# First self-attention: first weights, rows and turns placed in the first cross-attention's last batches, v projected behind the first scores

## The edit

- A new object `Ready` holds, at the end of SBUF, one region of 2 times 4 batches of context. The first cross-attention uses it for its two context buffers; the first self-attention uses the same bytes for its first normalised rows, q, k and v weights and first turned rows.
- In the cross-attention, statistics of the first four groups are taken at batches 117 and 118, the reciprocal root at 118, q's and k's weights are loaded and the rows scaled (on VectorE) at batch 122, v's weight is loaded at 126, and the rows are turned (TensorE) and kept (ScalarE) at 126 and 127.
- The self-attention's stage opens with the projections of q and k. The first scores follow, then v's projection, and VectorE turns v after the first maximum. ScalarE scales the second set's rows after k is kept.

```diff
@@ -432,6 +432,46 @@
     def fetch_hi(self, sp, gate_hi, up_hi):
         for n, out, src in (("gate_hi", gate_hi, self.hi_out[0]), ("up_hi", up_hi, self.hi_out[1])):
             sp.do.dma_start(out, src).then_inc(*self.s.e_in.at(n))

+class Ready:

+    END = 229344
+
+    def __init__(self, nc, s, X, consts, mats):
+        ctx, w = KD * BPG * S, KD * D
+        region = self.END - 2 * ctx * 4
+        self.s, self.mats, self.free = s, mats, region - 448
+        self.limit = self.free
+        tile = nc.alloc_sbuf_tensor_at("ready", [P, 2 * ctx], F32, offset=region)
+        self.ctx_in = [tile[:, i * ctx:(i + 1) * ctx].rearrange("p (k b s) -> p k b s", k=KD, b=BPG) for i in range(2)]
+
+        def part(at, size, k):
+            return tile[:, at:at + size].rearrange("p (k c) -> p k c", k=k)
+
+        def small(name, shape):
+            at, self.free = self.free, self.free + -(-int(np.prod(shape[1:])) * 4 // 32) * 32
+            assert self.free <= region
+            return nc.alloc_sbuf_tensor_at(f"ln_{name}_s0", shape, F32, offset=at)
+
+        self.ln = LayerNorm(nc, None, s, "s0", X, consts, None, 0, on_act=True, tiles=small)
+        self.ln.xn.append(part(0, GPS * D, GPS))
+        self.w = {"q": part(GPS * D, w, KD), "k": part(GPS * D + w, w, KD), "v": part(ctx, w, KD)}
+        self.xT = part(ctx + w, KD * GPS * P, KD)
+
+    def load(self, sp, names):
+        for n in names:
+            sp.do.dma_start(self.w[n], self.mats[n]).then_inc(*self.s.w_in["s0", n].at(0))
+
+    def turn(self, pe, k, banks):
+        bank, emptied = banks.take(("ready", k), self.s.t_xT, 0, k)
+        self.ln.turn_to(pe, 0, k, bank, emptied)
+
+    def keep_turned(self, act, k, banks):
+        act.wait_ge(self.ln.c.T, "s0", 0, k)
+        act.do.activation(self.xT[:, k, :], banks["ready", k][:, :], ACT.Copy).then_inc(*self.s.t_xT.at(0, k))

 class Opening:
...
@@ -475,11 +515,11 @@
         def split(name, shape):
             return Split(nc, stack, f"{name}_{tag}", shape)
 
-        self.opening = opening
+        self.opening, self.ready = opening, ready
         self.xT = opening.xT if opening else split("xT", [P, KD, GPS * P])
         self.ln = LayerNorm(nc, stack, s, tag, X, consts, self.xT)
         self.q = [sb(f"q{i}", [P, KD, BPS, 2, T]) for i in range(2)]
-        self.ctx_in = opening.ctx_in if opening else [sb(f"ctx_in{i}", [P, KD, BPG, S]) for i in range(2)]
+        self.ctx_in = (opening or ready).ctx_in if opening or ready else [sb(f"ctx_in{i}", [P, KD, BPG, S]) for i in range(2)]
         self.ctxT = opening.ctxT if opening else [split(f"ctxT{i}", [P, KD, SP]) for i in range(3)]
         self.kT = [sb(f"kT{i}", [P, KD, SP]) for i in range(3)]
         self.v = [sb(f"v{i}", [P, HG, SB, XD + 1]) for i in range(3)]
...
@@ -590,6 +631,10 @@
                 piece = self.gates.step(i, 2)
                 if piece is not None:
                     self.gates.leave(sp, piece)
+            if self.ready and i in (B - 6, B - 2):
+                sp.wait_ge(s.ctx_hi, tag, i + 1)
+                sp.wait_ge(s.ctx_lo, tag, i + 1)
+                self.ready.load(sp, "qk" if i == B - 6 else "v")
         if self.opening:
             sp.wait_ge(s.ctx_hi, tag, B - 1)
             sp.wait_ge(s.ctx_lo, tag, B - 1)
...
@@ -708,6 +753,8 @@
                 self.ln.turn(pe, n, j - 8, banks)
             if self.opening and n == SG and j in (8, 9):
                 self.opening.ln.turn(pe, 0, j - 8, banks)
+            if self.ready and 0 <= i - (B - 2) < KD:
+                self.ready.turn(pe, i - (B - 2), banks)
             if n < SG and j in (12, 13):
                 project_q(n, j - 12)
 
...
@@ -789,6 +836,9 @@
             if self.opening and 0 <= i - (B - 2) < 2:
                 act.wait_ge(s.k_ps, tag, B - 1, KD - 1)
                 self.opening.wq.split_hi(act, i - (B - 2))
+            if self.ready and 0 <= i - (B - 2) < KD:
+                act.wait_ge(s.ctx_lo, tag, B - 1)
+                self.ready.keep_turned(act, i - (B - 2), banks)
             if n < SG and j in (12, 13):
                 q(n, j - 12)
 
...
@@ -934,6 +984,14 @@
             if self.opening and 0 <= i - B < 2:
                 dve.wait_ge(s.k_ps, tag, B - 1, KD - 1)
                 self.opening.wq.split_lo(dve, i - B)
+            if self.ready and i == B - 6:
+                dve.wait_ge(s.ctx_hi, tag, B - BPG - 1)
+                dve.wait_ge(s.ctx_lo, tag, B - BPG - 1)
+                self.ready.ln.scale(dve, 0)
+            if self.ready and n == SG and j in (5, 6):
+                dve.wait_ge(s.x_bias, tag, GPS - 1)
+                for half in range(GPS // 2):
+                    self.ready.ln.take_stats(dve, 0, (j - 5) * (GPS // 2) + half)
             if n < SG and j in (5, 6):
                 dve.wait_ge(s.x_in[1], SG - 1)
                 if self.opening:
...
@@ -987,8 +1045,8 @@
                     self.gates.split_lo(pool, piece)
             if n < SG and j == 6:
                 self.ln.root(pool, n)
-            if self.opening and n == SG and j == 6:
-                self.opening.ln.root(pool, 0)
+            if (self.opening or self.ready) and n == SG and j == 6:
+                (self.opening or self.ready).ln.root(pool, 0)
             if n == 1 and j < 4 and self.opening:
                 add_y(1, j)
             if n + 1 < SG and 8 <= j < 12 and self.opening:
...
@@ -1112,15 +1170,15 @@

-    def __init__(self, nc, stack, s, X, consts, mats, w):
-        self.s, self.X, self.consts, self.mats = s, X, consts, mats
+    def __init__(self, nc, stack, s, X, consts, ready, w):
+        self.s, self.X, self.consts = s, X, consts
 
         def sb(name, shape, dt=F32):
             return stack.enter_context(nc.sbuf_tensor(f"{name}_s0", shape, dt))
 
-        self.ln = LayerNorm(nc, stack, s, "s0", X, consts, None, 2, on_act=True)
-        self.w = {n: sb(f"w_{n}", [P, KD, D]) for n in "qkv"}
-        self.xT = [sb(f"xT{i}", [P, KD, GPS * P]) for i in range(2)]
+        self.ln, self.w = ready.ln, ready.w
+        self.ln.xn.append(sb("ln_xn1", [P, GPS, D]))
+        self.xT = [ready.xT, sb("xT1", [P, KD, GPS * P])]
         self.q = [w.place(f"q{i}_s0", [P, KD, BPS, 2, T]) for i in range(2)]
         self.kT = [sb(f"kT{i}", [P, KD, GPS * P]) for i in range(2)]
         self.v = [w.place(f"v{i}_s0", [P, HG, BPS, XD + 1]) for i in range(2)]
...
@@ -1463,14 +1517,15 @@
 
     def tensor(self, pe):
         a, router, banks = self.self, self.router, self.banks
-        for k in range(KD):
-            a.turn(pe, 0, k, banks)
-        for name in "qkv":
+        for name in "qk":
             for m in range(KD):
                 a.project(pe, 0, name, m, banks)
         for g, now, j, after, rows, routed in self.steps():
             if now is not None:
                 a.scores(pe, g)
+            if g == 0:
+                for m in range(KD):
+                    a.project(pe, 0, "v", m, banks)
             if j == 3 and routed is not None:
                 self.places.count(pe, routed, banks)
             if g == G:
...
@@ -1492,14 +1547,11 @@
 
     def scalar(self, act):
         a, router, banks = self.self, self.router, self.banks
-        a.ln.scale_on_act(act, 0)
-        for k in range(KD):
-            a.keep_turned(act, 0, k, banks)
-        a.ln.scale_on_act(act, 1)
         for m in range(KD):
             a.keep_q(act, 0, m, banks)
         for m in range(KD):
             a.keep_k(act, 0, m, banks)
+        a.ln.scale_on_act(act, 1)
         for g, now, j, after, rows, routed in self.steps():
             if now is not None:
                 a.exponent(act, g)
...
@@ -1530,17 +1582,17 @@
                 dve.wait_ge(self.s.s_x0, i * GPS + n)
                 router.ln.take_stats(dve, i, n)
 
-        for i in range(2):
-            for j in range(GPS):
-                a.ln.take_stats(dve, i, j)
+        for j in range(GPS):
+            a.ln.take_stats(dve, 1, j)
         self.places.prepare(dve)
         for t in a.v:
             ins = dve.do.memset(t[:, :, :, XD:XD + 1], 1.0)
-        for m in range(KD):
-            a.turn_v(dve, 0, m, banks)
         for g, now, j, after, rows, routed in self.steps():
             if now is not None:
                 a.find_max(dve, g)
+            if g == 0:
+                for m in range(KD):
+                    a.turn_v(dve, 0, m, banks)
             if j == 3 and routed is not None:
                 self.places.add(dve, routed, banks)
             if j == 1 and routed is not None:
...
@@ -1566,8 +1618,7 @@
 
     def gpsimd(self, pool):
         a, router = self.self, self.router
-        for i in range(2):
-            a.ln.root(pool, i)
+        a.ln.root(pool, 1)
         for t in a.v_wide:
             ins = pool.do.memset(t[:, :, :, :, :], 0.0)
         ins.then_inc(*self.s.v_zero.at("s0"))
```

(22 more changed lines are left out.)

## The program it belongs to

```python
# x: (128, 32, 256), ctx_1024: (128, 257, 256), 16 heads of 16
x = x + _L0_xattn_ref(_layernorm(x), ctx_1024, ctx_1024, L0_xattn_Wq, L0_xattn_bq, ...)
x = x + _L0_attn_ref(_layernorm(x), L0_attn_w_Q, L0_attn_w_K, L0_attn_w_V)
x = x + _L0_ffn_ref(_layernorm(x), L0_ffn_router_w, L0_ffn_w_gate, L0_ffn_w_up, L0_ffn_w_down)
...  # the second layer: cross-attention, self-attention, a quantised product

def _L0_attn_ref(x, w_Q, w_K, w_V):
    q, k, v = ...  # x @ w, split into 16 heads of 16
    scores = jnp.einsum('bhtd,bhsd->bhts', q, k) / jnp.sqrt(jnp.asarray(HD, x.dtype))
    probs = jax.nn.softmax(scores, axis=-1)
    attn = jnp.einsum('bhts,bhsd->bhtd', probs, v)
    return attn.transpose(0, 2, 1, 3).reshape(Bs, Ts, H * HD)
```

## The kernel as it stood

| | |
|---|---|
| median of 3 runs | 2636.34 us (2632.74 to 2638.62) |
| the profiled execution's own time | 2635.41 us |
| its span in the profile | 2633.6 us |
| granted TensorE clock, mean over the span | 0.963 of full speed |
| TensorE (PE) busy | 2428.3 us, 92% |
| VectorE (DVE) busy | 1818.9 us, 69% |
| ScalarE (ACT) busy | 1230.1 us, 47% |
| GpSimd (POOL) busy | 839.8 us, 32% |

### One profiled run, no edit

The page is one execution under the profiler, slowest core; times in us unless marked ns, Lnnn a source line. Parts: engine busy times, 40 slices in busy tenths (PEclk is TensorE's granted clock), DMA queues, the critical chain, the costliest instruction groups (busy, mean ns, idle before and its releaser), DMA issues. The chain is left out here.

```text
span 2633.6 us, 102876 instructions
## 1 busy us (share of the span) xinstructions
PE 2428.3 (92%) x44640; PEld 1989.7 (76%) x44640; DVE 1818.9 (69%) x3904; ACT 1230.1 (47%) x2732; POOL 839.8 (32%) x732
## 2 busy tenths in 40 slices
PE   7999999999978866999995989989997999999997
PEld 6888888888845555888884777777776888888885
DVE  5677677767757754222225888888887788888886
ACT  5666565666534433333334666666664232322322
POOL 3233333332222112343334433334221232333231
PEclk9999999999989877999998999999998999999998
DMA  6445555444314144111115777777763000000000
GB/s 200 146 148 155 149 152 155 145 147 123 95 34 132 55 148 201 51 49 46 49 41 192 205 229 210 227 224 217 209 202 116 3 3 2 11 11 11 11 11 26
DMA packets 171903, 298.94 MB, mean 114 GB/s; under 512 B 26296, under 2 KB 104252, under 8 KB 161984
## 3 DMA queue, kind: packets, MB, share of 16 engines
q1 hardware_dynamic: 164640, 275.57, 34.3%
q0 software_dynamic: 6816, 16.79, 2.0%
HBM read 170.75 MB, written 78.77 MB: 95 GB/s over the span
## 5 line engine op out<-in xcount | busy, mean ns | idle before, releaser
L754 ACT ACTIVATE prob_x<-ps_score_x,neg_max_x 128x257 f32<-128x257 f32 x1024 | 402.6, 479 | 244.8 <-DVE neg_max_x L803 244.8
L803 DVE TENSOR_REDUCE neg_max_x<-ps_score_x 128x2 f32<-128x514 f32 x512 | 329.0, 684 | 100.1 <-PE ps_score_x L642 99.8
L653 PEld LDWEIGHTS ps_v_x<-v_wide_x,probT_x 128*32 128x32 f32 x18432 | 288.3, 109 | 100.9 <-issue 71.7
L653 PE MATMUL ps_v_x<-v_wide_x,probT_x 128*32 128x68 f32 x18432 | 335.1, 224 | 30.9 <-issue 21.8
L827 DVE STREAM_TRANSPOSE probT_x<-prob_x 128x1152 f32<-128x1152 f32 x256 | 346.0, 1352 | 0.0
L955 POOL TENSOR_TENSOR ctxT_x_lo<-ctx_in_x,ctxT_x_hi 128x514 fp32r<-128x514 f32 x128 | 154.5, 1208 | 417.2 <-ACT ctxT_x_hi L733 417.2
L2318 POOL TENSOR_TENSOR rot_s<-turned_s,swapped_s 128x512 f32<-128x512 f32 x128 | 164.3, 1295 | 328.0 <-DVE swapped_s L2247 288.7
L955 POOL TENSOR_TENSOR split<-loaded,split 128x514 fp32r<-128x514 f32 x128 | 153.2, 1197 | 323.6 <-ACT split L733 323.6
L230 PE MATMUL ps_x<-split,w_q_x_hi 128*128 128x258 f32 x1024 | 209.6, 302 | 19.9 <-POOL split L955 17.7
L642 PE MATMUL ps_score_x<-kT_x,q_x 32*64 32x257 f32 x4096 | 179.9, 405 | 24.7 <-ACT prob_x L754 20.7
L745 ACT ACTIVATE kT_x<-ps_x,bias_k 128x257 f32<-128x257 f32 x256 | 122.0, 477 | 163.7 <-PE ps_x L230 163.6
(11 more groups left out here) (284 smaller groups left out, 5998.9 us busy)
## 6 DMA issues: line engine op xcount, KB each, us to landing
v_wide_x<-v_x SPq DMA_DIRECT2D x512, 76.5 KB, 2.1
v_out_x<-v_x SPq DMA_DIRECT2D x128, 306.0 KB, 3.3
v_wide_x<-v_out_x SPq DMA_DIRECT2D x512, 76.5 KB, 2.8
ctx_in_x<-ctx SPq DMA_DIRECT2D x32, 1028.0 KB, 5.7
loaded<-ctx SPq DMA_DIRECT2D x32, 1028.0 KB, 6.4
gate_whole<-moe_experts SPq DMA_DIRECT2D x32, 256.0 KB, 3.7
lo_out<-gate_whole SPq DMA_DIRECT2D x32, 256.0 KB, 2.0
w_moe<-lo_out SPq DMA_DIRECT2D x8, 1024.0 KB, 8.8
```

Of the source, the lines that this page charges most:

```text
L653: ins = pe.do.matmul(self.ps_v[r * T:(r + 1) * T, b % 2, :, :], self.probT[b % 3][:, r, n * T:(n + 1) * T], self.v_wide[b % 4][:, :, r, n, ...
L754: act.do.activation(self.prob[b % 3][:, r, 0:S], self.ps[:, r, 0:S], ACT.Exp, bias=self.neg_max[b % 2][:, r:r + 1]).then_inc(*s.exp.at(tag ...
L803: dve.do.tensor_reduce(self.neg_max[b % 2][:, r], self.ps[:, r, 0:S], AX_X, ALU.max, negate=True).then_inc(*s.neg_max.at(tag, b, half))
```

## On the chip

Run time stayed within half a per cent, down by 0.32%.

Over 20 runs of each, taken together, the changed kernel has a median of 2631.86 us (2625.88 to 2641.68) and the kernel before one of 2639.53 us (2632.74 to 2651.66). The ratio is 0.9968, 95% interval 0.9956 to 0.9979: 8.4 us faster (0.0032 of 2639.53), with 5.5 to 11.6 us inside the interval; the two medians themselves are 7.7 us apart. The forecast was 7.0 us.

A forecast was written before the change was run, and what follows sets the result against it. Around the seam between cross-attention and self-attention, a serial chain was taken to bound the kernel, not a busy engine. Gains of 9.7 less 2.2 and 0.5 gave 7.0 us, from 2636.3 to 2629.3 us, between 2623 and 2635.

The forecast's parts named there:

- 8.66 us of opening go: Self-attention's opening: weight load, statistics, scaling and eight transposes before the first projection leave the stage, so q starts at once; 8.66 us gained.
- v behind the first scores fills about 1 us of idle time: Between self-attention's first scores and first weighing: v's projection, moved there, fills about 1 us of idle time.
- A colder start takes 2.2 us back: First projections without transposes ahead: q estimated at 7.2 us, k 0.7 us more, together 2.2 us lost.
- The moved transposes and evictions cost 0.5 us: Cross-attention's last batches: moved transposes and evictions mostly fit TensorE's free 1.15 us; 0.5 us charged.
- The strongest way to end slower: Loads delay v placements, added work slows last batches, TensorE stays at 0.50 through q, k, v: 2642 us; slower 0.06.

## Afterwards

### Why the prediction held, and which of its steps missed

Six traces bear on this: the kernel before, the changed kernel, and four part-changes (v's projection moved behind the first scores and nothing else; the weights loaded early and nothing else; all of the change but the early weights; all of it but v's new place).

**The main cause.** The self-attention's first projection had to wait for its rows: statistics (VectorE), root (GpSimd), scaling (ScalarE), transposes (TensorE) and evictions (ScalarE's copies of the turned rows), one after another, 8.62 us from the opening of the stage to q. With this chain and the weights' loads in the cross-attention's last batches q starts with the stage (0.00 us). That accounts for the measured gain of 8.4 us (5.5 to 11.6). With the early weights alone q still started at 8.62 us and the kernel took 0.9996 times as long (0.9978 to 1.0013). With all but the early weights q started at 2.51 us and the ratio was 0.9973 (0.9959 to 0.9986). With all but v's new place q started at 0.00 us and the ratio was 0.9954 (0.9938 to 0.9971). So the rows set the opening, and the load came second; by the traces both had to go to win all of it, while the ratios with and without the early weights (0.9968 and 0.9973) lie too close to tell apart.

**"8.66 us of opening go": held.** The trace showed 8.66 us from the first load to q; 8.62 us went, counted from the stage's first VectorE instruction.

**"v behind the first scores fills about 1 us of idle time": missed.** It is worth 0.00 us. From the end of k's projection to the first weighing it is 11.00 us before and 10.99 after; with v put back ahead of the scores, the opening of the stage to the first weighing is 19.80 us either way. With v moved and nothing else, the stretch from k's end took 11.48 us, as the first weighing then waited 0.42 us for v's DMA. The idle time was there, but v ahead of the scores had been covering something: k's eviction (771.82, below). With v behind the scores that eviction is a bare wait of 0.69 us, and the next turns wait 0.37 us for v's eviction, in place of waits of 0.49 us (second scores) and 0.77 us (q's next projection). The step counted the hole that v would fill, and not the one that it would leave. These rows are the kernel before:

```profile
771.62 3.60 PE L1171 MATMUL ps_s<-xT_s,w_v_s 128*128 128x512 f32 x8
...
771.82 0.60 ACT L1189 ACTIVATE kT_s<-ps_s 128x512 f32<-128x512 f32 x1 [1.12 <-PE ps_s L1171]
...
777.51 0.86 PE L1210 MATMUL ps_score_s<-kT_s,q_s 32*64 32x32 f32 x64 [0.49 <-DVE shifted_s L1223]
...
779.14 3.70 PE L1171 MATMUL ps_s<-xT_s,w_q_s 128*128 128x512 f32 x8 [0.77 <-ACT xT_s L1162]
```

**"A colder start takes 2.2 us back": missed.** The step put q at 7.2 us, twice k's time, and both together at 11.5 us. They took 8.80 us, and 9.18 before; the start was not colder. In the changed kernel the granted clock stood at the upper level when q started at 756.70, fell to the lower one 0.9 us later and rose again at 761.0. In the kernel before, it was at the lower level through the transposes (from 759.94) and for the first 4.2 us of q. These stretches are the changed kernel, and then the kernel before:

```profile
756.70:757.50 0.80, 0.80 (x2) 0.45 (x3) 0.77 (x3) 0.00 (x0) 0.00 (x0) 1.00 0.00 0
757.60:760.90 3.30, 3.30 (x5) 1.35 (x4) 2.19 (x13) 1.26 (x2) 1.62 (x3) 0.50 0.02 2
```

```profile
762.59:766.70 4.11, 4.11 (x5) 1.85 (x6) 0.00 (x0) 2.20 (x5) 4.11 (x2) 0.50 0.00 0
766.80:771.77 4.97, 4.97 (x13) 2.24 (x12) 0.00 (x0) 2.74 (x5) 1.84 (x1) 1.00 0.00 0
```

In all six traces q and k took 8.52 to 9.18 us, with the transposes ahead of them (9.18, 8.61, 8.52) or without (8.59, 8.80, 8.80), and the time goes with how much of it fell on the lower level (4.2, 3.0 and 2.8 us with, 3.0, 3.4 and 3.4 without). So losing the 2 us of transposes ahead of q cost nothing that shows. What made the clock stand higher when q started was not tested; TensorE's idle time at the opening was 2.31 us in the changed kernel and 8.27 us before.

**"The moved transposes and evictions cost 0.5 us": missed, they cost nothing measurable.** From the maximum of batch 117 to that of batch 127 it is 51.66 to 51.67 us in all six traces, with the moved work or without. The moved transposes went into waits: the first four took 0.60 us out of a wait of TensorE for ScalarE's exponential in the last batch, which shrank from 1.15 to 0.71 us, and the last scores came 3.30 us after the ones before them in both kernels. The 1.15 us that the step took for room in all the last batches is that one wait; from 700 to 730 us TensorE was busy for 10.00 of every 10 us. These rows are the kernel before, and then the changed one:

```profile
739.13 0.69 PE L642 MATMUL ps_score_x<-kT_x,q_x 32*64 32x257 f32 x16 [1.15 <-ACT prob_x L754]
```

```profile
739.41 0.60 PE L352 MATMUL ps_x<-constants,ready 128*128 128x128 f32 x4
...
740.73 0.69 PE L687 MATMUL ps_score_x<-kT_x,q_x 32*64 32x257 f32 x16 [0.71 <-ACT prob_x L801]
```

The added statistics delayed the maximum of batch 118 by 0.5 us; at batch 119 that was caught up. These rows of the changed kernel's VectorE show it: the maximum at 695.45 follows straight on the added statistics, without the idle time of 0.40 us that the one at 689.86 had ahead of it.

```profile
689.86 1.29 DVE L853 TENSOR_REDUCE neg_max_x<-ps_score_x 128x2 f32<-128x514 f32 x2 [0.40 <-PE ps_score_x L687]
...
694.92 0.39 DVE L305 BATCH_NORM_STATS2 ln_stats_s<-X 128x6 f32<-128x256 f32 x1
695.35 0.18 DVE L307 BATCH_NORM_AGGREGATE ln_mean_var_s<-ln_stats_s 128x2 f32<-128x6 f32 x1
695.45 1.26 DVE L853 TENSOR_REDUCE neg_max_x<-ps_score_x 128x2 f32<-128x514 f32 x2
```

**The strongest way to end slower** had the loads delay v's placements and the added work slow the batches. The unchanged pace of the last batches (51.66 us for 51.67) shows that neither happened. It also had TensorE at the lower clock through q, k and v; the lower level lasted 3.4 us of them.

**The sum.** Forecast: 9.7 - 2.2 - 0.5 = 7.0 us. By the traces: 8.62 for the opening, 0.38 for q and k, 0.00 for v, so the first weighing comes 9.00 us earlier after the opening (28.80 to 19.80). The total came out near because 1 us too much (v) and about 3.1 us too little (2.2 + 0.38 for q and k, 0.5 for the moved work) stood partly against each other, and the term that carried it was right. The mechanism was forecast; that 7.0 lies as near to 8.4 as it does is in part luck, as three of the four terms were off.

**Why the profiled pair differs by only 3.5 us** (spans of 2633.6 and 2630.1). The changed kernel's profiled execution was already 1.6 us behind at batch 112, ahead of the change, and its drain, from the maximum of the cross-attention's last batch to the opening, took 15.18 us for 14.05. The drain isn't the change's: it took 12.85 and 12.64 us in the two other kernels with early turns, and 12.88 and 12.97 in the two without. More went in later stretches that the change leaves alone: from the first weighing to the last maximum of the self-attention it is 181.58 us before and 182.40 after, and 181.90 to 183.69 in the other four; from there to VectorE's first product of gate and up rows in the experts it is 59.41 us before and 60.80 after, and 59.40 to 60.47 in the other four.

### What to carry to other kernels

At a stage's opening, look at what ends the first engine's idle time, and move that chain as a whole into the slack of the stage before: here the rows ended last (q at 8.62 us with the weights early), and the early weights were worth nothing until the rows were early too. Work taken from ahead of a dependent step fills idle time behind it, but also uncovers the wait that it had been hiding; compare from the last unchanged point to the next one, not by the step that moved. A gain of 0.3% needs many runs for the total and marks in the trace for the cause: one pair of spans showed 3.5 us, the marks 9.0, and 20 runs of each 8.4 (5.5 to 11.6).

### What the runs showed of the hardware that was not expected

The drain of the cross-attention differs by up to 2.5 us (15.18 us in the changed kernel, 12.64 in the same kernel with its weights loaded at the opening) with the same compute instructions in it, and TensorE's clock is the larger part: the 16 matmuls of the last output projection took 2.00 us in four traces, 2.91 in the kernel before and 3.68 in the changed one. Of the 2.5 us between those two kernels 1.68 lie there; most of the rest, 0.68 us, is a longer gap in TensorE's last weighing, which the profile puts down to no wait. These rows are the last output projection, and a stretch inside it with its granted clock, of the changed kernel, and then of the one with late weights:

```profile
750.71 3.68 PE L719 MATMUL ps_x<-w_o_x,attn_x 64*128 64x256 f32 x16 [0.38 <-DVE attn_x L897]
```

```profile
751.00:754.00 3.00, 3.00 (x16) 2.24 (x14) 0.00 (x0) 0.00 (x0) 0.00 (x0) 0.50 0.02 5
```

```profile
752.01 2.00 PE L715 MATMUL ps_x<-w_o_x,attn_x 64*128 64x256 f32 x16 [0.38 <-DVE attn_x L893]
```

```profile
752.20:753.80 1.60, 1.60 (x16) 1.27 (x14) 0.00 (x0) 0.00 (x0) 0.00 (x0) 1.00 0.04 10
```

The granted clock's records put the changed kernel at the lower level (0.50, 1.2 GHz) from 750.7 us, the start of this projection, to 754.2; in the kernel before it fell 0.9 us into the projection, and with late weights only at 758.4, after the stage had opened. In both kernels of these rows TensorE had been waiting in the drain before and within its last weighings (1.42 and 1.57 us in the changed kernel, 1.42 and 0.89 with late weights). The Trainium skill, TensorE: Matmul & The Clock Gate, Part 1: The HAM clock gate, says that one kernel can have a different number of matmuls at the lower clock at its start from run to run. The spread seen here is of that kind, but at a stage's drain and across kernels; no two traces of one kernel were compared.
